# Graph layer on Trainium2: the sum with the mirror stays in PSUM, and the multiply by A is split by row half

## The chip, the cores and the metric

One core of a Trainium2 chip runs the kernel. The metric is the device time of one execution in microseconds (us). PE is the matrix engine (TensorE), DVE is VectorE, ACT is ScalarE, POOL is GpSimd and SP is the engine that issues the loads.

## The reference

For each of 8 graphs b, with N = 2048 nodes, C = 64 channels and R = 16:

```python
Ws = 0.5 * (W + swapaxes(W, -1, -2))          # W is adj, [8, 2048, 2048]
A = sigmoid(U @ U.T)                          # the same for every graph
K = Ws * A[None]
deg = maximum(K.sum(-1), 1e-12)
d = rsqrt(deg)
K = K * d[:, :, None] * d[:, None, :]
y = w_scale * einsum('bnm,bmc->bnc', K, x)
out = layernorm(x + y)                        # over the channels
```

All in float32. S below is (W + W transposed) times A, without the half and without d.

## The kernel before, in words

S is symmetric, so only its upper half is made: the 2048 x 2048 matrix is cut into 4 x 4 blocks of 512 x 512, and `UNITS` (near the top) lists the ten blocks on and above the diagonal, six off it and four on it. A unit has four chunks, one per 128 rows. A chunk is 128 x 512, and in the diagonal units 128 x 512, 384, 256 and 128. That makes 40 chunks (`CHUNKS`), taken in 20 pairs. The first two units have their place in `s_store` doubled over the parity of the graph; the other eight are overwritten in each graph.

For a pair m, PE turns the mirror block of W out of `w_ring` into two PSUM banks of `mirror` (`turn_pair`, L951 to L978, with 64 x 64 transposes; bank h holds the rows of half h). The banks of two pairs are kept (`MIRROR_PAIRS = 2`); a ring of 21 places per graph (20 pairs and one for the turned result y) says whose banks a pair takes over. DVE then adds the block of W itself (`add_mirror`, L644 to L662: PSUM and `w_ring` in, `s_store` out), and multiplies by A in place (`times_a`, L664 to L675: `s_store` and `a_store` in, `s_store` out), with the sums of its rows accumulated into `row_sums`. `row_halves` (L428) views 512 columns as two sets of alternate 64, `mirrored_chunk` (L444) the PSUM banks in the same order. DVE's order per pair is add, add, multiply, multiply. The semaphore `summed` counts the adds, `s_ready` the multiplies, `mirrored` the pairs that PE turned.

GpSimd adds the chunks up by column into `colacc` (L600, L609) behind `s_ready`. When the 40 chunks are done, PE sums `colacc` over the partitions (`sum_columns`, L980, the multiplies of L990), ScalarE copies the result (L842), PE turns it (L1000), and DVE makes the degrees from it and `row_sums` (L683), ScalarE the root d (L846), DVE the scaled x (L695 to L707).

The products of a graph come one step later. For the lower half PE turns tiles of `s_store` into `turned` (`turn_group`, L1023), ScalarE copies them to `back` (`copy_back`, L848 to L856; four slots), and PE multiplies x by both (`natural_product` L1042, `back_product` L1050). `back_used` counts the tiles of `back` that PE has used; DVE waits for it before it writes into `s_store` again, at the first chunk of each unit (L651 to L659). The layer norm of a graph comes in the step after that: DVE scales y (L715) behind pair 1, takes the mean behind pair 5 (L721) and the variance behind pair 9 (L727 to L731), GpSimd adds x, centres and squares between its column adds (L554 to L569), and ScalarE takes the root of the variance (L858) behind the copy of tile 13, in its program ahead of the copy of tile 14.

So there are ten steps b = 0 to 9; in step b the chunks of graph b are made, the products of graph b-1 run, and graph b-2 is normalised. The six steps 2 to 7 have all three. Steps 0 and 1 lack the later parts, and step 0 makes A as well (logits on PE, L942 and L944, and the sigmoid on ScalarE, L824). Steps 8 and 9 have no chunks.

PE's order in a step is written by hand in `ORDERS` (L265 to L283): `mN` turns pair N, `tN` turns the tiles of group N, `gN` is half a group of products, `y0` turns y, `a0` turns pair 0 of the next graph, `s0` and `s1` are the column sums and their turning. Every engine works off its queue in order, so what stands behind a waiting instruction waits too. In `middle`, a normal step, `s0` stands ahead of the last half group `g31`.

SP loads W into `w_ring`, four slots of 1 MB in two halves of 512 KB (L512 to L535): a mirror block may be overwritten when PE has turned it (`mirrored`), the other kind when DVE has added it (`summed`). An off-diagonal unit takes two slots, a diagonal one takes one.

Of the kernel before, what the change touches and what calls it, by code (L numbers as in the profile page):

```python
# [37 lines left out]
P = 128  # L38
# [200 lines left out]
def first_odd(groups):  # L239
# [51 lines left out]
def propagate(nc, x, adj, U, w_scale, out):  # L291
    with ExitStack() as ctx:
# [20 lines left out]
        row_sums = sbuf("row_sums", [P, NT, KB])  # L313
# [186 lines left out]

        @block.sync
# [114 lines left out]
        def _(dve):  # L616
# [183 lines left out]
        def _(act):  # L800
# [20 lines left out]
            for c, (_, I, J, k, _, width) in enumerate(CHUNKS):  # L821
                act.wait_ge(a_logits, c + 1)
                a0 = A_AT[I, J, k]
                act.activation(a_store[:, a0:a0 + width], logit_bank(c)[:, 0:width], ACT.Sigmoid)\  # L824
                    .then_inc(a_ready, 1)

# [10 lines left out]
            def copy_column_sums(p, parity):  # L837
# [4 lines left out]
                act.activation(back[:, back_slot(parity, 0), :], turned[:, 0, :], ACT.Copy).then_inc(col_copied, 1)  # L842

# [39 lines left out]
            def step(b, parity):  # L883
                p, q = b - 1, b - 2
                if not has(b, 1) and has(b, 2):
# [255 lines left out]
```

## Time and profile before

| | |
|---|---|
| median of 3 runs | 647.29 us (646.63 to 718.77) |
| the profiled execution | 647.62 us, span of its trace 645.8 us |
| DVE busy | 503.7 us |
| PE busy | 513.0 us |
| GpSimd busy | 382.5 us |
| mean granted TensorE clock | 0.85 |
| read from HBM | 138.54 MB |

The span goes from the first to the last instruction of the trace; the time of the execution has 1.8 us more around it. The line numbers (L674) are those of the kernel printed above. In a timeline row, the two numbers at the front are the start and the length in us, xN is the count of merged instructions, and the bracket at its end is the idle time ahead of it and whose work ended that. In a row by groups, the bar stands ahead of the busy us and the mean ns of one, then come the idle us in front of the group and what ended them.

### The profile page before, as it was taken

To read this page: it belongs to the slowest core of one execution; us is meant where nothing else is said; L and a number is where in the kernel's file an instruction comes from. 1 tells how busy PE (TensorE), PEld (TensorE's weight loads), DVE (VectorE), ACT (ScalarE), POOL (GpSimd) and SP (SyncE) were. 2 spreads that over 40 slices of the span, in tenths; PEclk is the share of its full clock that TensorE was granted. 3 is DMA by queue.
4 is the path that set the end of the run, shared out by engine and by line. 5 is a ranking of instruction groups with operands and counts; after the bars stand their busy time and mean duration, and the time that the engine had idled before them with its cause. 6 is when DMAs were issued, how large, how long until landed. Compare 5 with 4: busy or idle time off the path is not lost.

```text
span 645.8 us, 15557 instructions
## 1 busy us (share of the span) xinstructions
PE 513.0 (79%) x5702; PEld 267.2 (41%) x5702; DVE 503.7 (78%) x1096; ACT 177.7 (28%) x331; POOL 382.5 (59%) x296
## 2 busy tenths in 40 slices
PE   5899899749498794968769695988949786797983
PEld 4454355334253442524435352534425343443441
DVE  4999679979967995959969699679969699693122
ACT  4433333123132221322223221322212231233432
POOL 0795167656956477645876469663876468664100
PEclk9755899958889696997969788897969879797998
DMA  8898789667938496666957869485956769330101
GB/s 268 299 360 258 256 296 325 229 222 276 318 125 287 156 316 230 214 214 223 296 202 253 266 218 296 167 291 163 334 201 214 251 240 328 140 103 2 33 1 34
DMA packets 104985, 143.75 MB, mean 223 GB/s; under 512 B 39376, under 2 KB 39376, under 8 KB 104912
## 3 DMA queue, kind: packets, MB, share of 16 engines
q1 hardware_dynamic: 88208, 138.56, 63.3%
q10 hardware_dynamic: 16704, 4.20, 2.9%
q8 instruction: 48, 0.79, 0.5%
q14 instruction: 25, 0.20, 0.1%
HBM read 138.54 MB, written 4.19 MB: 221 GB/s over the span
## 4 chain that ended last, share of the span: by engine, by line
DVE 41%; PE 29%; issue 19%; POOL 5%; ACT 2%; DMA 2%; DVEq 1%; POOLq 0%; SPq 0%; ACTq 0%
DVE s_store L674 20%; DVE s_store L661 14%; PE y L1046 11%; POOL colacc L609 5%; PE turned L1038 4%; PE y L1054 4%; PE mirror L976 4%; PE turned L990 2%; DVE x_scaled L704 1%; DMA w_ring<-in_adj_dram 1%; ACT back L855 1%; DVE d_half L698 1%; DVE squares L727 1%; DVE sums L721 1%; PE turned L942 1%
## 5 line engine op out<-in xcount | busy, mean ns | idle before, releaser
L609 POOL TENSOR_TENSOR colacc<-colacc,s_store 128x512 f32<-128x512 f32 (+3 forms) x221 | 280.6, 1270 | 82.6 <-DVE s_store L674 66.0
L674 DVE SCALAR_TENSOR_TENSOR s_store<-s_store,a_store 128x512 f32<-128x512 f32 (+1 forms) x320 | 272.6, 887 | 1.1 <-ACT a_store L824 0.5
L661 DVE TENSOR_TENSOR s_store<-mirror,w_ring 128x512 f32<-128x512 f32 (+1 forms) x320 | 179.2, 600 | 76.4 <-PE y L1054 62.1
L1046 PE MATMUL y<-s_store,x_scaled 128*64 128x512 f32 (+3 forms) x640 | 221.8, 590 | 1.6 <-DVE x_scaled L704 1.5
L855 ACT ACTIVATE back<-turned 128x512 f32<-128x512 f32 x240 | 131.8, 595 | 259.5 <-PE turned L1038 256.8
L1054 PE MATMUL y<-back,x_scaled 128*64 128x512 f32 (+3 forms) x576 | 199.6, 564 | 0.0
L976 PE MATMUL mirror<-ident,w_ring 64*128 64x64 f32 x2176 | 117.1, 246 | 40.4 <-DVE s_store L661 21.0
L976 PEld LDWEIGHTS mirror<-ident,w_ring 64*128 64x128 f32 x2176 | 95.4, 154 | 117.1 <-issue 76.5
L1038 PE MATMUL turned<-ident,s_store 64*128 64x64 f32 x1920 | 93.3, 241 | 50.1 <-ACT back L855 48.6
L1038 PEld LDWEIGHTS turned<-ident,s_store 64*128 64x128 f32 x1920 | 77.9, 152 | 93.6 <-issue 59.1
L600 POOL TENSOR_TENSOR colacc<-s_store 128x512 f32<-128x512 f32 (+1 forms) x32 | 36.5, 1139 | 124.9 <-DVE s_store L674 122.7
L1046 PEld LDWEIGHTS y<-s_store,x_scaled 128*64 128x64 f32 x640 | 54.8, 147 | 60.2 <-issue 49.7
L1054 PEld LDWEIGHTS y<-back,x_scaled 128*64 128x64 f32 x576 | 51.2, 143 | 24.4 <-issue 19.6
L990 PE MATMUL turned<-colacc,ones 128*32 128x512 f32 x64 | 10.3, 716 | 20.4 <-POOL colacc L609 20.4
L674 DVE DVE_READ_ACCUMULATOR s_store<-s_store,a_store 128x1 f32 x320 | 24.9, 78 | 0.0
L741 DVE TENSOR_TENSOR w_ring<-mirror,d_scale 128x512 f32<-128x512 f32 x2 | 1.4, 692 | 29.8 <-PE mirror L1019 29.8
L860 ACT ACTIVATE rstd<-var_inv 128x16 f32<-128x16 f32 x7 | 1.5, 216 | 78.6 <-DVE var_inv L731 78.6
L554 POOL TENSOR_TENSOR res<-res,x_in 128x1024 f32<-128x1024 f32 x7 | 17.9, 2554 | 6.5 <-DVE res L715 6.5
L842 ACT ACTIVATE back<-turned 128x512 f32<-128x512 f32 x8 | 4.8, 597 | 54.5 <-PE turned L990 46.7
L569 POOL TENSOR_TENSOR res<-res,rstd 128x1024 f32<-128x1024 f32 x7 | 13.6, 1938 | 7.6 <-ACT rstd L860 7.6
L704 DVE TENSOR_TENSOR x_scaled<-x_in,d_half 128x512 f32<-128x512 f32 x16 | 16.3, 1062 | 1.0 <-DVE d_half L698 0.8
L562 POOL TENSOR_TENSOR res<-res,neg_mean 128x1024 f32<-128x1024 f32 x7 | 16.0, 2284 | 1.5 <-DVE neg_mean L723 1.5
(70 smaller groups left out, 205.2 us busy)
## 6 DMA issues: line engine op xcount, KB each, us to landing
w_ring<-in_adj_dram SPq DMA_DIRECT2D x256, 512.0 KB, 6.5
x_in<-in_x_dram SPq DMA_DIRECT2D x8, 512.0 KB, 6.2
out_dram<-res ACTq DMA_DIRECT2D x7, 512.0 KB, 11.9
out_dram<-w_ring ACTq DMA_DIRECT2D x4, 128.0 KB, 2.1
res<-in_L_gnn_U_dram SPq DMA_DIRECT2D x1, 128.0 KB, 3.9
w_col<-in_L_gnn_w_scale_dram ACTq DMA_DIRECT2D x1, 0.5 KB, 3.3
```

The source lines that it names most:

```text
L554: pool.tensor_tensor(res[:, :, :], res[:, :, :], x_in[parity][:, :, :], ALU.add).then_inc(x_added, 1)
L600: pool.tensor_tensor(acc, chunk0[:, width0 - width:width0], chunk, ALU.add)\
L609: pool.tensor_tensor(acc, acc, chunk, ALU.add).then_inc(cols_added, 1)
L661: dve.tensor_tensor(row_halves(s_store[:, at:at + width]), mirrored_chunk(parity, c), row_halves(w_blocks(m, k, col0 // P, KB)), ALU.add). ...
L674: dve.scalar_tensor_tensor(out=chunk, in0=chunk, scalar=1.0, in1=a_store[:, a0:a0 + width], op0=ALU.mult, op1=ALU.mult, accum_out=row_sums ...
L704: dve.tensor_tensor(half_rows(x_scaled[:, :, :], odd), half_rows(x_in[parity][:, :, :], odd), half(d_half, odd).rearrange("p l (k o) -> p ...
L855: act.activation(row_halves(back[:, back_slot(parity, n), 0:width]), half_blocks(turned[:, :, at:at + width // 2]), ACT.Copy).then_inc(bac ...
L976: last = pe.transpose(banks[:, h, at:at + H], w_ring[row_half(h), load % W_SLOTS, j, P * k:P * k + P], ident[row_half(h), row_half(h)])
L990: last = pe.matmul(turned[32 * J:32 * J + 32, 0, :], ones[:, :], colacc[:, J * SB:J * SB + SB], start=True, stop=not any(CHUNKS[c][2] == J ...
L1038: last = pe.transpose(turned[:, h, to:to + H], s_store[row_half(h), at:at + P], ident[row_half(h), row_half(h)])
L1046: pe.matmul(y[lane(J), J % 2, P * block0:SB], x_scaled[:, KB * I + k, :], s_store[:, at:at + SB - P * block0], start=first[J] == ("natural ...
L1054: product = pe.matmul(y[lane(I), I % 2, 0:P * blocks], x_scaled[:, KB * J + k, :], back[:, back_slot(parity, n), into:into + P * blocks], ...
```

## The change

`add_mirror` writes its sum back over the mirrored chunk in PSUM and no longer into `s_store`. `times_a` reads the sum from there, in two instructions per chunk, one per row half h (a PSUM bank each), and writes each half to its columns of `s_store`; each has its own place in `row_sums`, which is twice as wide. Only the second increments `s_ready`. The wait for `back_used` moves from the add to the multiply. The banks of a mirror pair are now in use until the multiply is done, so `turn_pair` and the turning of y wait on `s_ready` in place of `summed`. PE's orders `second`, `middle` and `last` are written anew; in `middle`, `s0` now comes behind `g31`. ScalarE takes the order of its copies from the same lists (the t items stand in the same sequence as before), and its sigmoids of step 0 become a function that is called at the start of that step.

The diff, cut to its core (the orders `second` and `last` change in the same way as `middle`, and `last` ends in `g31 s0 s1` before and after):

```diff
...
     "middle": """
-        m1 y0 m2 t0 t1 g0 g1 m3 t2 m4 g2 g3 t3 m5 g4 g5 m6 t4 g6 g7 m7 t5 g8 g9 t6 m8 g10 g11 m9 t7 g12 g13 m10
-        t8 g14 m11 g15 t9 g16 g17 t10 m12 g18 m13 g19 t11 m14 g20 g21 m15 t12 g22 m16 g23 m17 t13 g24 m18 g25
-        m19 t14 g26 a0 g27 t15 g28 g29 g30 s0 g31 s1""",
+        m1 y0 t0 m2 t1 g0 g1 m3 t2 g2 g3 m4 t3 g4 m5 g5 t4 m6 g6 g7 t5 m7 g8 g9 t6 g10 m8 g11 t7 m9 g12 g13 t8
+        m10 g14 g15 m11 t9 g16 g17 t10 g18 m12 m13 g19 t11 g20 m14 g21 m15 t12 g22 m16 g23 m17 t13 g24 g25 m18
+        m19 t14 g26 g27 a0 t15 g28 g29 g30 g31 s0 s1""",
...
-        row_sums = sbuf("row_sums", [P, NT, KB])
+        row_sums = sbuf("row_sums", [P, NT, 2 * KB])
...
             def add_mirror(b, parity, c):
 
-                u, I, J, k, col0, width = CHUNKS[c]
+                _, I, J, k, col0, _ = CHUNKS[c]
                 m = LOAD_OF[I, J]
                 if c % 2 == 0:
                     dve.wait_ge(mirrored, b * NP + c // 2 + 1)
                     dve.wait_ge(w_landed[m % W_SLOTS][k // 2], 16 * (b * (NL // W_SLOTS) + m // W_SLOTS + 1))
+                chunk = mirrored_chunk(parity, c)
+                dve.tensor_tensor(chunk, chunk, row_halves(w_blocks(m, k, col0 // P, KB)), ALU.add).then_inc(summed, 1)
+
+            def times_a(b, parity, c):
+
+                u, I, J, k, _, width = CHUNKS[c]
+                dve.wait_ge(summed, b * NC + c + 1)
+                if c == 0 and has(b, 1):
+                    dve.wait_ge(row_summed, b)
+                if isinstance(b, int) and b == 0:
+                    dve.wait_ge(a_ready, c + 1)
                 if k == 0:
 
 
@@ -657,22 +673,13 @@
                     elif u == 0:
                         if due(count := (b - 1) * NB):
                             dve.wait_ge(back_used, count)
-                at = S_AT[parity, I, J, k]
-                dve.tensor_tensor(row_halves(s_store[:, at:at + width]), mirrored_chunk(parity, c),
-                                  row_halves(w_blocks(m, k, col0 // P, KB)), ALU.add).then_inc(summed, 1)
-
-            def times_a(b, parity, c):
-
-                _, I, J, k, _, width = CHUNKS[c]
-                dve.wait_ge(summed, b * NC + c + 1)
-                if c == 0 and has(b, 1):
-                    dve.wait_ge(row_summed, b)
-                if isinstance(b, int) and b == 0:
-                    dve.wait_ge(a_ready, c + 1)
                 at, a0 = S_AT[parity, I, J, k], A_AT[I, J, k]
-                chunk = s_store[:, at:at + width]
-                dve.scalar_tensor_tensor(out=chunk, in0=chunk, scalar=1.0, in1=a_store[:, a0:a0 + width], op0=ALU.mult, op1=ALU.mult,
-                                         accum_out=row_sums[:, KB * I + k, J:J + 1]).then_inc(s_ready, 1)
+                for h in range(2):
+                    product = dve.scalar_tensor_tensor(
+                        out=row_halves(s_store[:, at:at + width])[:, h], in0=mirrored_chunk(parity, c)[:, h], scalar=1.0,
+                        in1=row_halves(a_store[:, a0:a0 + width])[:, h], op0=ALU.mult, op1=ALU.mult,
+                        accum_out=row_sums[:, KB * I + k, 2 * J + h:2 * J + h + 1])
+                product.then_inc(s_ready, 1)
...
+                groups = GROUPS if has(b, 0) else END_GROUPS
+                for kind, item in tensor_order(order_name(b)):
+                    if kind == "t":
+                        for n, placed in groups[item][1]:
+                            copy_back(p, 1 - parity, n, placed, groups[item][1][-1][0])
...
@@ -958,7 +970,7 @@
                 elif due(count := (b - step_before) * NC + 2 * n + 2):
-                    pe.wait_ge(summed, count)
+                    pe.wait_ge(s_ready, count)
                     waited = True
...
                     if kind == "y":
-                        pe.wait_ge(summed, b * NC + 2 if has(b, 0) else B * NC)
+                        pe.wait_ge(s_ready, b * NC + 2 if has(b, 0) else B * NC)
...
```

## Rows read from the trace of the kernel before

**Rows 1.** The page's busy times.

```profile
PE 513.0 (79%) x5702; PEld 267.2 (41%) x5702; DVE 503.7 (78%) x1096; ACT 177.7 (28%) x331; POOL 382.5 (59%) x296
```

**Rows 2.** The page's chain of waits, by engine.

```profile
DVE 41%; PE 29%; issue 19%; POOL 5%; ACT 2%; DMA 2%; DVEq 1%; POOLq 0%; SPq 0%; ACTq 0%
```

**Rows 3.** Groups by shape, whole span: busy us, mean ns, idle before.

```profile
L609 POOL TENSOR_TENSOR colacc<-colacc,s_store 128x512 f32<-128x512 f32 x141 | 216.1, 1532 | 51.7 <-DVE s_store L674 41.2
L674 DVE SCALAR_TENSOR_TENSOR s_store<-s_store,a_store 128x512 f32<-128x512 f32 x224 | 213.3, 982 | 1.1 <-ACT a_store L824 0.5
...
L661 DVE TENSOR_TENSOR s_store<-mirror,w_ring 128x512 f32<-128x512 f32 x224 | 144.8, 680 | 76.4 <-PE y L1054 62.1 <-PE mirror L976 13.2 <-DMA w_ring<-in_adj_dram 0.6
...
L674 DVE DVE_READ_ACCUMULATOR s_store<-s_store,a_store 128x1 f32 x320 | 24.9, 78 | 0.0
L674 DVE SCALAR_TENSOR_TENSOR s_store<-s_store,a_store 128x128 f32<-128x128 f32 x32 | 22.2, 695 | 0.0
L674 DVE SCALAR_TENSOR_TENSOR s_store<-s_store,a_store 128x256 f32<-128x256 f32 x32 | 21.4, 668 | 0.0
L674 DVE SCALAR_TENSOR_TENSOR s_store<-s_store,a_store 128x384 f32<-128x384 f32 x32 | 20.1, 629 | 0.0
...
L661 DVE TENSOR_TENSOR s_store<-mirror,w_ring 128x384 f32<-128x384 f32 x32 | 17.4, 543 | 0.0
...
L661 DVE TENSOR_TENSOR s_store<-mirror,w_ring 128x256 f32<-128x256 f32 x32 | 13.3, 415 | 0.0
...
L661 DVE TENSOR_TENSOR s_store<-mirror,w_ring 128x128 f32<-128x128 f32 x32 | 8.8, 276 | 0.0
```

**Rows 4.** The adds' line alone: duration in ns.

```profile
L661 DVE TENSOR_TENSOR s_store<-mirror,w_ring x320: 272/677/693, 13.2 to 578.3; 128x512 f32<-128x512 f32 x128, 128x256 f32<-128x256 f32 x32
```

**Rows 5.** Timeline of DVE in one step: start, us, instruction.

```profile
210.43 1.29 DVE L661 TENSOR_TENSOR s_store<-mirror,w_ring 128x512 f32<-128x512 f32 x2 [4.73 <-PE y L1054]
...
212.56 0.69 DVE L674 SCALAR_TENSOR_TENSOR s_store<-s_store,a_store 128x512 f32<-128x512 f32 x1
...
221.02 1.27 DVE L661 TENSOR_TENSOR s_store<-mirror,w_ring 128x512 f32<-128x512 f32 x2
...
225.28 2.45 DVE L674 SCALAR_TENSOR_TENSOR s_store<-s_store,a_store 128x512 f32<-128x512 f32 x1
...
251.24 0.25 DVE L731 RECIPROCAL var_inv<-var 128x16 f32<-128x16 f32 x1
257.92 1.15 DVE L661 TENSOR_TENSOR s_store<-mirror,w_ring 128x512 f32<-128x512 f32 x2 [6.43 <-PE y L1054]
```

**Rows 6.** Timeline of GpSimd (POOL) there.

```profile
206.89 1.26 POOL L609 TENSOR_TENSOR colacc<-colacc,s_store 128x512 f32<-128x512 f32 x1
...
224.82 2.36 POOL L554 TENSOR_TENSOR res<-res,x_in 128x1024 f32<-128x1024 f32 x1
```

**Rows 7.** Timeline of PE.

```profile
65.66 1.08 PE L990 MATMUL turned<-colacc,ones 128*32 128x512 f32 x4 [1.70 <-POOL colacc L609]
...
134.35 1.94 PE L990 MATMUL turned<-colacc,ones 128*32 128x512 f32 x8 [6.55 <-POOL colacc L609]
...
208.28 1.06 PE L990 MATMUL turned<-colacc,ones 128*32 128x512 f32 x8 [1.74 <-POOL colacc L609]
...
227.39 0.67 PE L976 MATMUL mirror<-ident,w_ring 64*128 64x64 f32 x16
...
229.86 0.71 PE L976 MATMUL mirror<-ident,w_ring 64*128 64x64 f32 x16
...
252.43 1.12 PE L1038 MATMUL turned<-ident,s_store 64*128 64x64 f32 x16 [5.20 <-ACT back L855]
...
283.05 1.07 PE L990 MATMUL turned<-colacc,ones 128*32 128x512 f32 x8 [1.90 <-POOL colacc L609]
...
583.88 1.06 PE L990 MATMUL turned<-colacc,ones 128*32 128x512 f32 x8 [2.46 <-POOL colacc L609]
```

**Rows 8.** Six us of a step: busy times, PEclk, DMA share, GB/s.

```profile
232.00:238.00 6.00, 4.94 (x69) 2.50 (x66) 5.89 (x13) 1.37 (x3) 4.22 (x4) 1.00 1.07 383
```

More of the change, by code:

```diff
@@ L268 @@
     "second": """
-        t0 m0 m1 t1 g0 g1 t2 g2 g3 t3 g4 m2 m3 g5 t4 g6 g7 t5 g8 m4 m5 g9 t6 g10 g11 t7 g12 g13 m6 m7 t8 g14 g15
-        t9 g16 g17 t10 m8 m9 g18 g19 t11 g20 g21 t12 g22 m10 m11 g23 t13 g24 m12 g25 m13 t14 g26 m14 g27 m15 t15
-        g28 m16 g29 m17 g30 g31 m18 m19 a0 s0 s1""",
+        t0 m0 m1 t1 g0 g1 t2 g2 g3 t3 g4 m2 g5 m3 t4 g6 g7 t5 g8 m4 g9 m5 t6 g10 g11 t7 g12 g13 m6 t8 g14 m7 g15
+        t9 g16 g17 t10 m8 g18 m9 g19 t11 g20 g21 t12 m10 g22 g23 m11 t13 g24 m12 g25 m13 t14 g26 g27 m14 m15 t15
+        g28 g29 m16 g30 m17 g31 m18 m19 a0 s0 s1""",
     "middle": """
-        m1 y0 m2 t0 t1 g0 g1 m3 t2 m4 g2 g3 t3 m5 g4 g5 m6 t4 g6 g7 m7 t5 g8 g9 t6 m8 g10 g11 m9 t7 g12 g13 m10
-        t8 g14 m11 g15 t9 g16 g17 t10 m12 g18 m13 g19 t11 m14 g20 g21 m15 t12 g22 m16 g23 m17 t13 g24 m18 g25
-        m19 t14 g26 a0 g27 t15 g28 g29 g30 s0 g31 s1""",
+        m1 y0 t0 m2 t1 g0 g1 m3 t2 g2 g3 m4 t3 g4 m5 g5 t4 m6 g6 g7 t5 m7 g8 g9 t6 g10 m8 g11 t7 m9 g12 g13 t8
+        m10 g14 g15 m11 t9 g16 g17 t10 g18 m12 m13 g19 t11 g20 m14 g21 m15 t12 g22 m16 g23 m17 t13 g24 g25 m18
+        m19 t14 g26 g27 a0 t15 g28 g29 g30 g31 s0 s1""",
     "last": """
-        m1 y0 m2 t0 t1 g0 g1 m3 t2 m4 g2 g3 t3 m5 g4 g5 m6 t4 g6 g7 m7 t5 g8 g9 t6 m8 g10 g11 m9 t7 g12 g13 m10
-        t8 g14 m11 g15 t9 g16 g17 t10 m12 g18 m13 g19 t11 m14 g20 g21 m15 t12 g22 m16 g23 m17 t13 g24 m18 g25
+        m1 y0 t0 m2 t1 g0 g1 m3 t2 g2 g3 m4 t3 g4 m5 g5 t4 m6 g6 g7 t5 m7 g8 g9 t6 g10 m8 g11 t7 m9 g12 g13 t8
+        m10 g14 g15 m11 t9 g16 g17 t10 g18 m12 m13 g19 t11 g20 m14 g21 m15 t12 g22 m16 g23 m17 t13 g24 g25 m18
         m19 t14 g26 g27 t15 g28 g29 g30 g31 s0 s1""",
@@ L499, in has, with order_name @@
             return not isinstance(b, int) or 0 <= b - lag < B
+        def order_name(b):
+            return ("first" if not has(b, 1) else "second" if not has(b, 2) else "end" if not has(b, 0) else
+                    "last" if not has(b, -1) else "middle")
         @block.sync
@@ L819, in _ @@
             act.wait_ge(table_loaded, 1)
[L821 to L825, printed above, removed]
             def copy_y(q, bank, done):
@@ L842, in copy_column_sums, with logistics @@
                 act.activation(back[:, back_slot(parity, 0), :], turned[:, 0, :], ACT.Copy).then_inc(col_copied, 1)
+            def logistics():
+                for c, (_, I, J, k, _, width) in enumerate(CHUNKS):
+                    act.wait_ge(a_logits, c + 1)
+                    a0 = A_AT[I, J, k]
+                    act.activation(a_store[:, a0:a0 + width], logit_bank(c)[:, 0:width], ACT.Sigmoid)\
+                        .then_inc(a_ready, 1)
             def root_degrees(p):
@@ L891, in step @@
                     return
+                if not has(b, 1):
+                    logistics()
                 if has(b, 2):
@@ L896, in step @@
                     root_degrees(p)
-                    for _, tiles in GROUPS if has(b, 0) else END_GROUPS:
-                        for n, placed in tiles:
-                            copy_back(p, 1 - parity, n, placed, tiles[-1][0])
+                groups = GROUPS if has(b, 0) else END_GROUPS
[3 more added lines that the diff above has]
+                            copy_back(p, 1 - parity, n, placed, groups[item][1][-1][0])
                             if n == ROOT_AT and has(b, 2):
@@ L1087, in step @@
                 groups = GROUPS if has(b, 0) else END_GROUPS
-                name = ("first" if not has(b, 1) else "second" if not has(b, 2) else "end" if not has(b, 0) else
-                        "last" if not has(b, -1) else "middle")
-                for kind, n in tensor_order(name):
+                for kind, n in tensor_order(order_name(b)):
                     if kind == "m":
```

## Prediction

> **What bounds the kernel now.** I read the page's busy shares first: PE 79%, DVE 78%, no engine full [rows 1]. The chain of waits puts 41% on DVE, 29% on PE and 19% on issue [rows 2]: the bound passes from one to the other. So I took one step of the pipeline, from one column-sum multiply on PE to the next, 208.28 to 283.05 us, 74.8 us [rows 7]; six of the eight such steps are alike, as (583.88 - 134.35) / 6 = 74.9.
>
> In such a step DVE stands idle twice [rows 5]: 4.73 us before the adds of pair 0, which wait for the last back product of the step before (PE issues it behind the column sums, and those wait for GpSimd's tail [rows 6]), and 6.43 us before those of pair 10, which wait for products too. These hang on a loop: ScalarE takes the root of the variance before its next copy; DVE finishes the variance at 251.24 + 0.25 us; PE, which has waited 5.20 us for that copy, goes on at 252.43 [rows 7]. With some 0.8 us of smaller gaps DVE is idle about 12.0 and busy 62.8 us a step.
>
> The busy time is not all work. The same multiply of 128x512 takes 0.69 us at 212.56 and 2.45 us at 225.28, and ends at 227.7, half a microsecond (its own columns) after GpSimd's add of 224.82 + 2.36 = 227.2 [rows 5, 6]. Over the whole trace multiplies of 512 columns average 982 ns, against 680 for the add of the same size, and those of 384, 256 and 128 columns 629, 668 and 695 against 543, 415 and 276 [rows 3]. The adds, with one operand in PSUM and one in SBUF, are never held: their maximum is 693 ns [rows 4]. The multiplies read both operands from SBUF, as GpSimd's adds do. Held time: 224 x 0.302 + 32 x (0.086 + 0.253 + 0.419) = 91.9 us, 11.5 a step.
>
> **The change part by part.**
> *The multiply's first operand moves to PSUM.* It then has the operand places of the add that is never held, so I take all 11.5 us a step away. The ends are 0 (still held) and 11.5. GpSimd's 512-column add averages 1532 ns [rows 3], and 1.26 us where DVE stands idle (206.89 [rows 6]): it gets lighter by 0.27 each, which keeps its tail from growing while DVE hurries.
> The Trainium skill (SBUF — State Buffer, "Who interferes with whom") says that a DVE instruction with at most one SBUF input does not contend with GpSimd and one with two does; by that rule the whole held time goes, and the trace agrees for the adds, with 693 ns at most; no row of before shows a multiply out of PSUM.
> *One multiply becomes two.* 40 more multiplies a step. Two unblocked adds take 1.29 us, each 0.68 long, so the second starts 0.61 after the first [rows 5]; columns cost (680 - 543) / 128 = 1.07 ns each, 0.55 for 512, so 0.06 is fixed. With the accumulator read (78 ns, mostly covered [rows 3]) I take 0.08 per added piece, between 0.06 and 0.06 + 0.08 = 0.14: 3.2 us a step (2.4 to 5.6). The wider row-sum reduction adds 64 columns, 0.07.
> The Trainium skill speaks against this part: Perfetto Trace Analysis, "Optimizing Scalar/DVE Operations", puts about 60 ns on each DVE instruction on SBUF and about 125 on PSUM. By it the step would carry 40 x 0.125 for the new pieces and 40 x 0.065 for the multiplies that move, 7.6 us in place of 3.2; the add's 0.06 with a PSUM input does not bear it out.
> *The add writes PSUM.* No row shows DVE writing there. Ends: nothing gained or lost, and the fixed part twice, +0.06 x 40 = 2.4 us. I take 0, the add's own row being nearest.
> DVE's work per step: 62.8 - 11.5 + 3.2 + 0.1 = 54.6.
> *The mirror pair is held until the multiply.* PE's transposes of pair n+2 now wait for s_ready of pair n. A full pair takes DVE 2 x 0.61 + 4 x (0.27 + 0.08) = 2.6 us; the transposes may start when pair n is done and are wanted 2.6 us later. They take about 0.6, and m plus two product halves 2.47 (227.39 to 229.86), so m, t, g, g come to 3.05 [rows 7]. PE's slack falls from 3.1 us (one more multiply, 1.2, and a pair of 2.4, less 0.6) to 2.0. Queued behind such an m are the products, and behind them the back_used that DVE wants.
> The turning of y waits for pair 0's multiply in place of its add; it sits behind m1, which comes later than either: 0.
> *The orders.* The last product now precedes the column sums, and back_used is asked for at the multiply, so pair 0 of the next step is added and multiplied without the 4.73 us wait. ScalarE's rewritten loop issues the same copies in the same order: 0. Loads are triggered at the same events: 0, but see the rival.
>
> **The sum.** I lay a step out along its loop. T is the end of DVE's last multiply.
> 1. The column sums start at T + 1.5 by GpSimd's tail (one add of 1.26 behind the last multiply; before, at 206.89 + 1.26, it was T + 2.4 with T = 210.43 - 4.73 = 205.70), but PE, with its products now ahead of them, comes only at T + 3.0.
> 2. Column sums 1.06, ScalarE's copy 0.7, turning them 0.5, transposes m1 0.7: pair 1 is there at T + 6.0. DVE has done pair 0 by T + 2.7 and idles 3.3.
> 3. From there to pair 2's adds: adds 1.2, degrees 0.6, multiply 1.4, then d, x_scaled and the scaling of y, 3.9: 7.1. (Before, 210.43 to 221.02 took 10.6, of it 2.4 for pair 0, so 8.2; I take 1.1 off because GpSimd holds d and x_scaled less.) Pair 2, 2.6. Wait for m3, which sits behind two product halves at the low clock, 1.4. Seven pairs 18.6, mean 1.4, variance 1.6. Together 32.7; the variance is ready at T + 38.7.
> 4. Root, one copy and PE's wake-up 1.0 (before: 0.94).
> 5. PE then has all from t8 to the last product. It did this from 252.43 to 281.1, 28.7 us (283.05 less the 1.90 it waited), with one group half left behind the sums (0.9) and pair 10 mostly done before (0.6): 30.0 with waits of 0.3 taken off. In it DVE works on pairs 10 to 19, 20.4 us with the split, waits 5.8 for pair 10's products and 2.1 for m12, and ends 2.9 before PE.
> The loop: 3.0 + 32.7 + 1.0 + 30.0 = 66.7, and from DVE's side 54.6 + 3.3 + 1.4 + 5.8 + 2.1 = 67.2, less some rounding. I take 66.7: 8.2 less than 74.9.
> Six such steps: -49. The step from 65.66 to 134.35 has no variance; PE waits there 6.55 us for GpSimd behind DVE, so DVE is its bound: -11.5 + 3.3 + 2 of new waits = -6.2. The first 65.7 us: the logit multiplies run on PE at 0.5 clock and pace it once DVE speeds up; I take -3.7 of the 8 that the held time offers. The last 61.9 us hold no adds: 0. The total is -49 - 6 - 4 = -59. The profiled execution took 647.6 us (span 645.8 and 1.8 around it), beside a median of 647.3: I forecast 588.
>
> **The rivals.**
> *PE's lateness forms a convoy (slower).* If each full pair's transposes come only after mult, then t, g, g, m in a row, a pair costs 3.65 in place of 2.6, 12 full pairs 12.6 us a step: 79.3, +4.4 a step, about 678 with the ends. It decides from 0.41 us of added wait per pair (8.2 / 20). For it: PE already waits 0.2 to 2 us at adds, and PE's work is near DVE's. Against: PE needs 3.05 per group but there are only 16 groups to 20 pairs, and the orders spread m among the halves.
> *The multiply stays held.* If PSUM on one side does not free it, DVE keeps 11.5 us and pays 3.2: 74.9 + 3.3 - 4 (pair 0's wait) + 2 (ring) = 76 or so, 656 in all. Against: the adds' maximum.
> *The loads become the bound.* Off the diagonal a unit takes 2.1 MB per two pairs, 5.3 us: 396 GB/s, where the busiest 6 us showed 383 at a DMA share of 1.07 [rows 8]. The four units after the first would take 5.5 or more and lose their slack: +2 to 3 a step, 607.
> *The loop is shorter still.* If PE keeps full clock through t8 and m3 is not late, 30.0 becomes 27 and 1.4 goes, with pair 1 earlier: 61 to 62 a step, 557.
>
> **How the numbers follow.** The forecast holds 0.68 with its neighbourhood of 570 to 606; the shorter loop 0.12, the loads 0.11, the convoy 0.05, the multiply still held 0.04. The low end, 556, is the shorter loop; the high end, 634, is a step of 73 (66.7 + 2.4 each for PSUM writes and the upper piece cost + 1.5 of lateness), which leaves the last two rivals out. A measurement here tells about 2%, 13 us. Faster by over 2%: the first three, 0.91, less 0.03 for several small losses at once, 0.88; within 2%: the multiply still held (656) and part of that 0.03, 0.05; slower: the convoy and the rest, 0.07.
>
> **What would show it.** Right: both halves of the multiply at a minimum near their mean (about 415 ns for 256 columns) with GpSimd running; GpSimd's 512-column add down to about 1.3 us; steps of 65 to 69 us between column sums; DVE's wait at pair 10 still there (4 to 6 us), that at pair 0 gone and one of about 3 at pair 1 in its place; pairs 3 to 9 without gaps over 0.5. Wrong: multiplies still up to 2 us; DVE idle before most adds, released by PE's transposes; PE waiting on w_ring loads by more than 3 us a step.

## The result, and the profile after

| | before | changed |
|---|---|---|
| median, us | 646.96 (645.97 to 718.77) | 594.06 (593.81 to 595.24) |
| ratio to before, 95% interval | | 0.9191 [0.9172, 0.921] |
| span of the profiled execution, us | 645.8 | 592.0 |
| mean granted TensorE clock | 0.850 | 0.876 |

The change makes the kernel 8.1% faster, 53 us; the forecast was 588, within 556 to 634. The ratios and their intervals leave out runs in a slower state of the chip, such as the 718.77 us of the kernel before; the medians and ranges given in us hold all runs. The page of the changed kernel, busy times and chain by engine, answers to [rows 1, 2]:

```profile
PE 500.4 (85%) x5702; PEld 263.9 (45%) x5702; DVE 445.1 (75%) x1736; ACT 177.2 (30%) x331; POOL 330.3 (56%) x296
...
PE 63%; DVE 24%; issue 9%; ACT 3%; DMA 1%; DVEq 0%; ACTq 0%
```

DVE is busy 58.6 us less, GpSimd 52.2 us less (382.5 to 330.3), PE 12.6 less. The chain now runs mostly over PE (63%, before 29%). The groups by shape over the whole span answer to [rows 3], with the multiplies now at L678, the adds at L657 and GpSimd's column adds at L614:

```profile
L614 POOL TENSOR_TENSOR colacc<-colacc,s_store 128x512 f32<-128x512 f32 x141 | 180.2, 1278 | 60.9 <-DVE s_store L678 50.6
...
L678 DVE SCALAR_TENSOR_TENSOR s_store<-mirror,a_store 128x256 f32<-128x256 f32 x448 | 162.9, 416 | 18.5 <-PE y L1066 17.6 <-ACT a_store L849 0.5 <-DVE row_sum L687 0.4
L657 DVE TENSOR_TENSOR mirror<-mirror,w_ring 128x512 f32<-128x512 f32 x224 | 146.3, 692 | 67.4 <-PE mirror L988 62.8 <-issue 4.4
...
L678 DVE DVE_READ_ACCUMULATOR s_store<-mirror,a_store 128x1 f32 x640 | 52.6, 82 | 0.0
...
L678 DVE SCALAR_TENSOR_TENSOR s_store<-mirror,a_store 128x192 f32<-128x192 f32 x64 | 20.2, 353 | 0.0
...
L678 DVE SCALAR_TENSOR_TENSOR s_store<-mirror,a_store 128x128 f32<-128x128 f32 x64 | 15.8, 284 | 0.0
...
L678 DVE SCALAR_TENSOR_TENSOR s_store<-mirror,a_store 128x64 f32<-128x64 f32 x64 | 11.7, 221 | 0.0
...
L736 DVE TENSOR_SCALAR var<-squares 128x16 f32<-128x16 f32 x7 | 6.7, 954 | 0.2
```

and the line of the multiplies by itself, duration min/median/max in ns, answers to [rows 4]:

```profile
L678 DVE SCALAR_TENSOR_TENSOR s_store<-mirror,a_store x640: 218/414/425, 14.7 to 527.7; 128x256 f32<-128x256 f32 x128, 128x128 f32<-128x128 f32 x32
```

The reader is to see three things. No multiply is held any more: of 640 the longest is 425 ns, where one of before took 2.45 us. GpSimd's column add of 512 columns takes 1278 ns on average where it took 1532, so it had been held as well. And the add, which now writes PSUM, takes 692 ns for 680.

DVE's timeline of one step, from one column-sum multiply (195.94) to the next (263.67), answers to [rows 5]:

```profile
196.08 0.42 DVE L678 SCALAR_TENSOR_TENSOR s_store<-mirror,a_store 128x256 f32<-128x256 f32 x1 [1.22 <-PE y L1066]
...
198.90 1.30 DVE L657 TENSOR_TENSOR mirror<-mirror,w_ring 128x512 f32<-128x512 f32 x2 [1.35 <-PE mirror L988]
...
207.71 0.41 DVE L678 SCALAR_TENSOR_TENSOR s_store<-mirror,a_store 128x256 f32<-128x256 f32 x1
208.05 0.07 DVE L678 DVE_READ_ACCUMULATOR s_store<-mirror,a_store 128x1 f32 x1
208.05 0.41 DVE L678 SCALAR_TENSOR_TENSOR s_store<-mirror,a_store 128x256 f32<-128x256 f32 x1
...
209.70 1.30 DVE L657 TENSOR_TENSOR mirror<-mirror,w_ring 128x512 f32<-128x512 f32 x2 [0.54 <-PE mirror L988]
...
231.61 1.07 DVE L736 TENSOR_SCALAR var<-squares 128x16 f32<-128x16 f32 x1
232.72 0.25 DVE L738 RECIPROCAL var_inv<-var 128x16 f32<-128x16 f32 x1
235.81 1.16 DVE L657 TENSOR_TENSOR mirror<-mirror,w_ring 128x512 f32<-128x512 f32 x2 [2.84 <-PE mirror L988]
239.43 0.42 DVE L678 SCALAR_TENSOR_TENSOR s_store<-mirror,a_store 128x256 f32<-128x256 f32 x1 [2.46 <-PE y L1066]
...
244.69 1.16 DVE L657 TENSOR_TENSOR mirror<-mirror,w_ring 128x512 f32<-128x512 f32 x2 [2.69 <-PE mirror L988]
```

and PE's, with the column sums that bound the steps, to [rows 7]:

```profile
64.42 1.89 PE L1002 MATMUL turned<-colacc,ones 128*32 128x512 f32 x8 [0.45 <-issue]
...
129.17 1.93 PE L1002 MATMUL turned<-colacc,ones 128*32 128x512 f32 x8 [3.81 <-DVE s_store L678]
...
195.94 1.07 PE L1002 MATMUL turned<-colacc,ones 128*32 128x512 f32 x8
...
233.91 1.12 PE L1050 MATMUL turned<-ident,s_store 64*128 64x64 f32 x16 [5.72 <-ACT back L863]
...
263.67 1.06 PE L1002 MATMUL turned<-colacc,ones 128*32 128x512 f32 x8
...
530.58 1.07 PE L1002 MATMUL turned<-colacc,ones 128*32 128x512 f32 x8 [0.60 <-issue]
```

The steps 2 to 7 take (530.58 - 129.17) / 6 = 66.9 us on average, before 74.9. In the step shown DVE has its large idle times at pair 0's multiply (1.22), pair 1's add (1.35), at pair 10 (2.84 before the add and 2.46 before the multiply) and at pair 12 (2.69). Two half multiplies follow each other 0.34 us apart (207.71, 208.05).

The six steps are less alike than before (there 73.9 to 76.2 us): they take 66.8, 67.7, 71.8, 66.5, 64.2 and 64.5 us in turn. The longest, the one after the step shown, starts with 4.45 us in which DVE is idle before the adds of pair 0, and the profile names nothing that ended this wait:

```profile
265.67 1.30 DVE L657 TENSOR_TENSOR mirror<-mirror,w_ring 128x512 f32<-128x512 f32 x2 [4.45 <-issue]
```

The trace of each version of the changed kernel below has such a wait once too, at the start of the same step (4.3 to 5.4 us), and that of the kernel before with the new orders one of 3.7; the kernel before waits there for products, as in its other steps. The cause stays open. The other five steps average 65.9 us. The last two ran at a granted clock of 0.95 and 0.92, the four before them at 0.86 to 0.90.

### The profile page after: what moved, and what is told of

Its sections match the earlier page's. It is cut to its first block, busy times and chain, and to the rows that moved or that the text cites. A ratio compares the mean times of both kernels' runs of the same rounds, so it can differ in the third digit from the quotient of the medians.

```text
span 592.0 us, 16229 instructions
## 1 busy us (share of the span) xinstructions
PE 500.4 (85%) x5702; PEld 263.9 (45%) x5702; DVE 445.1 (75%) x1736; ACT 177.2 (30%) x331; POOL 330.3 (56%) x296
## 4 chain that ended last, share of the span: by engine, by line
PE 63%; DVE 24%; issue 9%; ACT 3%; DMA 1%; DVEq 0%; ACTq 0%
PE y L1058 25%; PE mirror L988 12%; DVE s_store L678 10%; PE turned L1050 9%; PE y L1066 8%; DVE mirror L657 7%; PE turned L1002 2%; PE y L954 2%; PE turned L954 1%; DVE x_scaled L711 1%; ACT back L863 1%; PE y L956 1%; PE turned L956 1%; DVE squares L734 1%; DVE var L736 1%
## 5 line engine op out<-in xcount | busy, mean ns | idle before, releaser
L614 POOL TENSOR_TENSOR colacc<-colacc,s_store 128x512 f32<-128x512 f32 (+3 forms) x221 | 236.3, 1069 | 104.7 <-DVE s_store L678 88.5
L657 DVE TENSOR_TENSOR mirror<-mirror,w_ring 128x512 f32<-128x512 f32 (+1 forms) x320 | 181.2, 612 | 67.4 <-PE mirror L988 62.8
L678 DVE SCALAR_TENSOR_TENSOR s_store<-mirror,a_store 128x256 f32<-128x256 f32 (+3 forms) x640 | 205.7, 377 | 18.5 <-PE y L1066 17.6
L1066 PE MATMUL y<-back,x_scaled 128*64 128x512 f32 (+3 forms) x576 | 197.4, 551 | 0.0
L988 PE MATMUL mirror<-ident,w_ring 64*128 64x64 f32 x2176 | 115.9, 247 | 15.9 <-DVE s_store L678 10.3
L1050 PE MATMUL turned<-ident,s_store 64*128 64x64 f32 x1920 | 90.9, 237 | 43.7 <-ACT back L863 37.4
L1050 PEld LDWEIGHTS turned<-ident,s_store 64*128 64x128 f32 x1920 | 76.1, 148 | 90.1 <-issue 60.4
L678 DVE DVE_READ_ACCUMULATOR s_store<-mirror,a_store 128x1 f32 x640 | 52.6, 82 | 0.0
L559 POOL TENSOR_TENSOR res<-res,x_in 128x1024 f32<-128x1024 f32 x7 | 16.6, 2368 | 6.3 <-DVE res L722 6.3
L849 ACT ACTIVATE a_store<-y 128x512 f32<-128x512 f32 (+1 forms) x20 | 11.5, 576 | 14.3 <-PE y L956 14.3
```

Source lines behind the costliest of these rows:

```text
L614: pool.tensor_tensor(acc, acc, chunk, ALU.add).then_inc(cols_added, 1)
L657: dve.tensor_tensor(chunk, chunk, row_halves(w_blocks(m, k, col0 // P, KB)), ALU.add).then_inc(summed, 1)
L678: product = dve.scalar_tensor_tensor(out=row_halves(s_store[:, at:at + width])[:, h], in0=mirrored_chunk(parity, c)[:, h], scalar=1.0, in1 ...
L988: last = pe.transpose(banks[:, h, at:at + H], w_ring[row_half(h), load % W_SLOTS, j, P * k:P * k + P], ident[row_half(h), row_half(h)])
L1050: last = pe.transpose(turned[:, h, to:to + H], s_store[row_half(h), at:at + P], ident[row_half(h), row_half(h)])
L1066: product = pe.matmul(y[lane(I), I % 2, 0:P * blocks], x_scaled[:, KB * J + k, :], back[:, back_slot(parity, n), into:into + P * blocks], ...
```

## The experiments

Each ran beside the kernel before on the same chip. Ratios are to that, with the 95% interval. They came in three sets, and the median of the kernel before was 644.8 us beside the first (the four that undo parts of the change), 646.1 beside the second (whole multiplies, and the late root in both kernels) and 644.9 beside the third (the other four).

### Undoing parts of the change

**The changed kernel with PE's old orders.**

```diff
-ORDERS = { ... the new second, middle, last ... }
+ORDERS = { ... those of the kernel before ... }
```

> The changed kernel with PE's old orders. Theory (the gain is mostly the held time that the multiply from PSUM loses): 605 to 620 us, with the split multiplies at 415 ns and no more, and DVE's wait at pair 0's multiply back because the last products stand behind the column sums again. Rival (the gain comes from the new orders): 635 or more.

Measured: 598.6 us, ratio 0.928 [0.9251, 0.9308]. The groups of its trace:

```profile
L678 DVE SCALAR_TENSOR_TENSOR s_store<-mirror,a_store 128x256 f32<-128x256 f32 x448 | 163.0, 416 | 43.9 <-PE y L1066 43.1 <-ACT a_store L849 0.5 <-DVE row_sum L687 0.4
L657 DVE TENSOR_TENSOR mirror<-mirror,w_ring 128x512 f32<-128x512 f32 x224 | 146.3, 692 | 41.1 <-PE mirror L988 35.3 <-issue 4.4 <-DMA w_ring<-in_adj_dram 1.3
```

The halves are as short as in the changed kernel, and its steps 2 to 7 average (532.22 - 128.61) / 6 = 67.3 us. DVE waits 43.1 us for products at its multiplies where the changed kernel waits 17.6, but 35.3 us for the mirror where that waits 62.8: one wait for the other. So the new orders are worth about 1% (0.928 against 0.9191 and, run again, 0.9169), and the time came out under the 605 to 620 that I expected of this kernel. The gain is nearly all there without them. (This kernel keeps the later release of the mirror banks, the wait for `back_used` at the multiply and ScalarE's rewritten loop, so it shows what these and the place of the operand bring together.)

**The kernel before with the new orders alone.**

```diff
-ORDERS = { ... the old second, middle, last ... }
+ORDERS = { ... the new ones ... }
```

> The kernel before with the new orders alone; the sum still goes to s_store and the multiply is whole. Theory (held time): 635 to 650 us, multiplies of 512 columns still near 980 ns, the 4.7 us wait at pair 0 shorter but given back at pair 1. Rival (the orders are the gain): 600 to 615.

Measured: 639.4 us, ratio 0.991 [0.9884, 0.9936], some 1% again.

```profile
L674 DVE SCALAR_TENSOR_TENSOR s_store<-s_store,a_store 128x512 f32<-128x512 f32 x224 | 206.9, 953 | 1.1 <-ACT a_store L824 0.5
...
L661 DVE TENSOR_TENSOR s_store<-mirror,w_ring 128x512 f32<-128x512 f32 x224 | 144.8, 680 | 75.4 <-PE y L1054 38.0 <-PE mirror L976 31.5 <-issue 3.7
```

The multiplies are held nearly as before (953 ns on average, before 982), and DVE's wait for products falls from 62.1 to 38.0 us while its wait for the mirror rises from 13.2 to 31.5: what is saved at pair 0 is largely given back at the pairs after it, as expected.

**The kernel before with the late release of the mirror banks.**

```diff
                 elif due(count := (b - step_before) * NC + 2 * n + 2):
-                    pe.wait_ge(summed, count)
+                    pe.wait_ge(s_ready, count)
...
                     if kind == "y":
-                        pe.wait_ge(summed, b * NC + 2 if has(b, 0) else B * NC)
+                        pe.wait_ge(s_ready, b * NC + 2 if has(b, 0) else B * NC)
```

> The kernel before, old orders, but PE's transposes and the turning of y wait for the multiply (s_ready) where they waited for the add. It is the price of the longer hold alone. My estimate of 1 us a step: 650 to 660. Rival (a convoy of late transposes): 670 or more, with DVE idle before most adds.

Measured: 649.0 us, ratio 1.0048 [1.0026, 1.0071]: 3 us by the ratio and 4 by the medians, less than my 1 us a step and just under the range of 650 to 660. Who waited for whom (us in all, times, the longest):

```profile
PE mirror L976 <- DVE s_store L674: 51.4, 56, 3.4
...
PEld mirror L976 <- DVE s_store L674: 44.4, 38, 2.4
...
DVE s_store L661 <- PE mirror L976: 22.0, 21, 3.2
```

PE now waits 51.4 and 44.4 us for the multiplies (it waited 21.0 and 33.4 for the adds before), but DVE waits only 22.0 us for the mirror, before 13.2. PE's lateness stays inside the two pairs of buffering, with multiplies that were still held. The convoy doesn't form.

**The kernel before with the multiply split, operands still in SBUF** (`row_sums` is twice as wide here too).

```diff
...
-                chunk = s_store[:, at:at + width]
-                dve.scalar_tensor_tensor(out=chunk, in0=chunk, ..., accum_out=row_sums[:, KB * I + k, J:J + 1]).then_inc(s_ready, 1)
+                for h in range(2):
+                    half_chunk = row_halves(s_store[:, at:at + width])[:, h]
+                    product = dve.scalar_tensor_tensor(out=half_chunk, in0=half_chunk, ...,
+                        accum_out=row_sums[:, KB * I + k, 2 * J + h:2 * J + h + 1])
+                product.then_inc(s_ready, 1)
```

> The kernel before with each multiply in two halves, both operands still in SBUF. If the gain is the place of the operand, this is slower than before: 3.2 us a step of added pieces, two thirds of them on the path, and each half can be held on its own: 660 to 680. Rival (two short multiplies are held less than one long one): 630 to 645, with the two halves together under 982 + 78 ns on average.

Measured: 716.9 us, ratio 1.1097 [1.107, 1.1125]. It is slower by far more than I expected. Its groups:

```profile
L675 DVE SCALAR_TENSOR_TENSOR s_store<-s_store,a_store 128x256 f32<-128x256 f32 x448 | 278.4, 671 | 1.1 <-ACT a_store L828 0.5
...
L609 POOL TENSOR_TENSOR colacc<-colacc,s_store 128x512 f32<-128x512 f32 x141 | 185.0, 1312 | 99.8 <-DVE s_store L675 99.8
...
L675 DVE SCALAR_TENSOR_TENSOR s_store<-s_store,a_store 128x192 f32<-128x192 f32 x64 | 39.4, 650 | 0.0
...
L675 DVE SCALAR_TENSOR_TENSOR s_store<-s_store,a_store 128x128 f32<-128x128 f32 x64 | 24.3, 414 | 0.0
L675 DVE SCALAR_TENSOR_TENSOR s_store<-s_store,a_store 128x64 f32<-128x64 f32 x64 | 23.3, 398 | 0.0
```

A half of 256 columns averages 671 ns, where out of PSUM it takes 416. Held time by shape, against the changed kernel's halves: 448 x 0.255 + 64 x (0.297 + 0.130 + 0.177) = 153 us, where the whole multiplies were held 91.9. How it comes about shows in one place of its DVE and GpSimd timelines:

```profile
221.82 0.41 DVE L675 SCALAR_TENSOR_TENSOR s_store<-s_store,a_store 128x256 f32<-128x256 f32 x1
...
222.17 1.48 DVE L675 SCALAR_TENSOR_TENSOR s_store<-s_store,a_store 128x256 f32<-128x256 f32 x1
```

```profile
222.06 1.30 POOL L609 TENSOR_TENSOR colacc<-colacc,s_store 128x512 f32<-128x512 f32 x1 [0.80 <-DVE s_store L675]
```

The half that starts at 222.17 runs to 223.65, 0.3 us after GpSimd's add (222.06 + 1.30 = 223.36). I read it so: a boundary between two short multiplies is one more place where GpSimd's add can go first, and then DVE stands for the whole of it; only this one place was followed in the trace. GpSimd is the winner: its add falls from 1532 to 1312 ns. So the two halves of the change can't be priced one by one from before: the split alone costs 72 us, and moving the operand away from SBUF, with the waits that move with it, then brings 118 (716.9 to 598.6). I had kept the held time and the price of the pieces apart as independent terms, which holds only where nothing is held.

**The changed kernel with whole multiplies, row sums left out.**

```diff
-                for h in range(2):
-                    product = dve.scalar_tensor_tensor(... [:, h] ..., accum_out=...)
-                product.then_inc(s_ready, 1)
+                dve.tensor_tensor(row_halves(s_store[:, at:at + width]), mirrored_chunk(parity, c),
+                                  row_halves(a_store[:, a0:a0 + width]), ALU.mult).then_inc(s_ready, 1)
```

> The changed kernel with each chunk multiplied in one tensor_tensor out of PSUM, which leaves the row sums out. It takes the split and the accumulator read away. By my 0.08 us for each of 40 pieces, 3.2 us less DVE work a step, about half of it on the loop that sets the step: 580 to 586 us. If a piece costs the skill's 125 ns on PSUM: 7.6 less work a step and 570 or under. If the split is off the path: 592 or more.

Measured: 578.9 us (573.9 to 584.3), ratio 0.8914 [0.8844, 0.8984]. Its multiply:

```profile
L677 DVE TENSOR_TENSOR s_store<-mirror,a_store 128x512 f32<-128x512 f32 x224 | 144.0, 677 | 18.6 <-PE y L1062 17.8 <-ACT a_store L845 0.5 <-DVE row_sum L683 0.4
```

and that line by itself, duration min/median/max in ns:

```profile
L677 DVE TENSOR_TENSOR s_store<-mirror,a_store x320: 277/676/693, 14.6 to 513.9; 128x512 f32<-128x512 f32 x128, 128x256 f32<-128x256 f32 x32
```

This is the test of the operand's place without the split: of 320 whole multiplies out of PSUM none takes more than 693 ns, the same maximum as the adds have, where from SBUF the 512-column ones averaged 982. (It is a plain multiply, without the accumulator of the two kernels.) DVE is busy 415.8 us where the changed kernel has 445.1: 29.3 / 8 = 3.7 us a step for split and accumulator reads, 0.09 a piece, against my 3.2. The Trainium skill's figure of about 125 ns for DVE on PSUM (Perfetto Trace Analysis, "Optimizing Scalar/DVE Operations") gives an estimate of 40 x 0.125 = 5.0 us for these pieces. The 7.6 in my expectation was wrong for this run: it also counts 2.6 for the move to PSUM, which this kernel does not undo. Steps 2 to 7 average (517.26 - 127.95) / 6 = 64.9 us for 66.9, so a little over half of it lay on the path. The median lies 1 us under the range of 580 to 586 that I gave; the interval of the ratio stands for 571 to 580 us and only touches it.

### The loop through the variance

```diff
-ROOT_AT, STORE_AT = 13, 26
+ROOT_AT, STORE_AT = 17, 26
...
-                            if n == ROOT_AT and has(b, 2):
+                            if n == (ROOT_AT if has(b, 0) else 13) and has(b, 2):
                                 root_variance(q)
```

In the changed kernel:

> The changed kernel with the root of the variance moved behind the copy of tile 17 in ScalarE's program (steps 2 to 7; it was behind tile 13). Theory (PE's 5.7 us wait at t8 and through it DVE's 5.3 at pair 10 are on the loop): PE goes on at once, 3.5 to 5 us less a step, 564 to 573 us. Rival (PE's or DVE's own work is the bound and the wait only moves to another place): 588 or more.

Measured: 566.8 us, ratio 0.8744 [0.867, 0.8817]; in the third set, 568.5 us, ratio 0.8805 [0.8755, 0.8854]:

> The changed kernel with the late root again, for its time beside the others of this chip: 560 to 570, some 27 us under the changed kernel. If the earlier difference came from the chip and not from the edit, it is under 10 us.

In the kernel before:

> The kernel before with the same later root. Theory (the loop through the root set the step before as well): DVE's 6.4 us wait at pair 10 shrinks by 4 to 5, 617 to 625 us. Rival: 640 or more.

Measured: 621.3 us, ratio 0.9617 [0.9564, 0.9671]. All are in the ranges of the loop: one line in ScalarE's program is worth some 25 us in either kernel (24.3 in the changed one and 24.8 in the one before, each by medians beside the kernel that it changes; the ratios 0.9191 and 0.8744, of different sets, would make it 29), so the loop of step 4 of my sum set the time before and after. A step of the changed kernel with the late root shows what is left (PE, then DVE, in its later run):

```profile
226.36 0.53 PE L988 MATMUL mirror<-ident,w_ring 64*128 64x64 f32 x10 [1.94 <-DMA w_ring<-in_adj_dram]
```

```profile
233.72 1.17 DVE L657 TENSOR_TENSOR mirror<-mirror,w_ring 128x512 f32<-128x512 f32 x2 [2.30 <-PE mirror L988]
```

PE no longer waits for the copy (5.7 us), but 1.9 us for a load, and DVE still waits 2.3 us at pair 12 for m12. The last run of this set adds to the late root that m12 is turned earlier, in `middle` and in `last`:

```diff
-... g15 m11 t9 g16 g17 t10 g18 m12 m13 g19 ...
+... g15 m11 t9 g16 g17 m12 t10 g18 m13 g19 ...
```

> The late root, and in the orders of steps 2 to 7 the transposes m12 moved ahead of t10 and g18, since DVE waits 2.3 to 2.7 us at pair 12 for them. If that wait is on the loop now: 1.0 to 1.5 us less a step than the late root alone, 555 to 562. If m12, which must wait for pair 10's multiply, only stops PE's queue there, or the loads bound the step: the same as the late root alone within 3 us, or slower.

Measured: 565.7 us, with single runs from 558.9 to 576.2, beside 561.2 to 569.1 for the late root alone. Two of its four runs (558.9 and 560.3) are quicker than all five of the late root alone and lie in the range of the account in which the wait is on the path; the other two (571.2 and 576.2) are slower than all five. In its trace, the quickest run, the wait of 2.3 us has become one of 1.26 a little later (237.04), and the steps average (497.08 - 128.99) / 6 = 61.3 us for 62.3. That speaks for a part of the wait being on the path, but the scatter leaves no ratio with an interval, so it is not shown. The late root is the version that beats both kernels: 568.5 us beside 592.8 of the changed kernel on the same chip.

### Why step 0 gained so little

> The changed kernel again, on one chip with the next three. Every account of the change gives 591 to 597 us; it is the level that the others are set against.

Measured: 592.8 us, ratio 0.9169 [0.9117, 0.9221], the level for this comparison.

Step 0 ends at 64.42 us where it ended at 65.66 [rows 7]. PE's timeline in it: transposes of a pair, the first of four logit multiplies, the next pair's transposes.

```profile
30.83 1.45 PE L988 MATMUL mirror<-ident,w_ring 64*128 64x64 f32 x16
32.22 0.61 PE L954 MATMUL turned<-back 96*128 96x512 bf16 x1
...
33.84 1.46 PE L988 MATMUL mirror<-ident,w_ring 64*128 64x64 f32 x16
```

and the windows 16 to 32 us of both traces (busy us of PE, PEld, DVE, ACT, POOL with counts, then PEclk, DMA share, GB/s), of the kernel before:

```profile
16.00:32.00 16.00, 13.31 (x120) 6.96 (x116) 15.07 (x34) 6.87 (x13) 11.18 (x8) 0.80 0.84 295
```

and of the changed kernel, with its next window below it:

```profile
16.00:32.00 16.00, 14.52 (x110) 7.74 (x106) 13.51 (x52) 6.40 (x11) 9.50 (x8) 0.57 0.80 265
32.00:48.00 16.00, 16.00 (x110) 8.26 (x107) 14.28 (x60) 6.39 (x13) 13.20 (x13) 0.50 1.01 348
```

From one pair's transposes to the next are 3.01 us, with no gap. PE's granted clock is already 0.57 in this window, where before it was 0.80; from 32 to 64 us it is 0.50 in both. There PE is the full engine of the changed kernel (16.00 of 16 us, DVE 14.28), where DVE was that of the kernel before (16.00, PE 15.35). At 0.50, the lower of its levels (1.2 GHz), PE's own work of a pair is longer than DVE's 2.6 us.

```diff
                 pe.matmul(out, u_t_left[0:2 * PARTS * R, rows], u_t_right[0:2 * PARTS * R, columns],
-                          start=True, stop=False)
-                pe.matmul(out, u_t_left[0:PARTS * R, rows], u_t_low[0:PARTS * R, columns],
-                          start=False, stop=True).then_inc(a_logits, 1)
+                          start=True, stop=True).then_inc(a_logits, 1)
```

> The changed kernel without the second logit multiply of each chunk in step 0 (it leaves out the low part of the logits). Theory (PE paces step 0 of the changed kernel: 16 transposes of 1.39 us at half clock and four logit multiplies of 0.54 make its 3.01 us a pair, where DVE needs 2.6): PE needs 1.9 us a pair, DVE becomes the bound, 12 x 0.4 + 4 x 0.5 = 7 us less, 585 to 589 in all and 57 to 58 for step 0. Rival (step 0 fell short for DVE's or the loads' sake): within 2 us of the changed kernel.

Measured: 589.6 us, ratio 0.9123 [0.9071, 0.9174], 3.2 us less than the changed kernel. Its PE ends step 0 here:

```profile
58.53 1.08 PE L1000 MATMUL turned<-colacc,ones 128*32 128x512 f32 x4 [1.45 <-POOL colacc L614]
```

That is 58.5, against 64.66 in the changed kernel's second trace: 6.1 us less where I expected 7: PE did pace step 0. But of these only 3.2 arrive at the end, and the total lies half a microsecond above the range of 585 to 589. The next bound in step 0 is DVE, as the expectation had it: in the window 32 to 48 us of this kernel it is busy 15.81 of 16 us. The loads are close behind (DMA share 1.05, 387 GB/s), and the two short waits of DVE near there, 0.2 us each, are for them:

```profile
32.00:48.00 16.00, 12.19 (x102) 6.26 (x100) 15.81 (x77) 6.21 (x14) 13.25 (x14) 0.50 1.05 387
```

and the steps after it are longer: step 1 takes 66.0 us for 65.1, step 2 68.0 for 66.9. Why they are longer was not tried.

## Why the prediction was right, and where it was off

**The held time.** I took all of it away, 11.5 us a step, and no multiply of the changed kernel is held. Three runs carry this: with the operand in PSUM and the old orders the kernel takes 598.6 us, with new orders and the operand in SBUF 639.4, and whole multiplies out of PSUM are not held either (693 ns at most). The rule of the Trainium skill that I set beside it (SBUF — State Buffer, "Who interferes with whom") says the same, and here a run for the multiply itself now stands behind it, 425 ns at most.

**The pieces.** 0.34 us from half to half is 0.27 of columns and 0.07 on top; I took 0.08. The Trainium skill's figure of about 125 ns per DVE instruction on PSUM (Perfetto Trace Analysis, "Optimizing Scalar/DVE Operations") isn't borne out as a price in a row of such instructions: the measured price of the new pieces is 3.7 us a step, where 40 x 0.125 gives 5.0. The move to PSUM, for which I worked out 2.6 from it, shows no price: a half of 256 columns takes 0.41 us unheld from SBUF (221.82 in the split kernel) and 0.416 out of PSUM. The add into PSUM costs 12 ns more in its own length (692 for 680), the two in a row 1.28 to 1.30 for 1.27 to 1.29, so my 0 stands within some 0.01 us per add.

**The loop.** Laid against the step of 195.94 to 263.67:

| stretch | forecast, us | measured, us |
|---|---|---|
| column sums start after DVE's last multiply | 3.0 | 2.5 |
| column sums to pair 1 turned | 3.0 | 2.9 |
| pair 1 to the variance | 32.7 | 34.1 (198.86 to 232.97) |
| variance to t8 | 1.0 | 0.9 |
| t8 to the next column sums | 30.0 | 29.8 |
| the step | 66.7 | 67.7; mean of six 66.9 |

The last four measured stretches sum to 67.7; the forecast's sum to 66.7. The stretch that was forecast too short is the one with the normalisation's small instructions. The scaling of the mean and of the variance took 0.97 and 1.07 us (231.61), each on 128x16, where over the trace of before they averaged 0.175. They now run while GpSimd adds, and end with one of its adds: the variance's ends at 231.61 + 1.07 = 232.68, GpSimd's third of the six below at 228.71 + 3 x 1.33 = 232.70 if they are equally long:

```profile
228.71 7.99 POOL L614 TENSOR_TENSOR colacc<-colacc,s_store 128x512 f32<-128x512 f32 x6
```

My sum had them at their unheld length. It had also taken 1.1 us off because GpSimd would hold d and x_scaled less: the scaling of d took 0.86 us for 1.23, but x_scaled 2.26 for 2.27. These misses, 1.7 + 0.5 us, were in part made up by shorter waits (0.98 us in place of 1.4) and shorter pairs. DVE's busy time in the six steps averages 54.6 us, as forecast; since the pieces and the small instructions cost more than my terms, others must have cost less, so this agreement is in part luck.

**The waits.** I forecast 3.3 us at pair 1, 1.4 at pair 3, 5.8 at pair 10 and 2.1 at pair 12. Measured: 1.22 at pair 0's multiply and 1.35 at pair 1, 0.54, 5.30, 2.69. That pair 0 would be multiplied without a wait was wrong: PE comes to the last product, g31, later than DVE to that multiply. My own sum had it: it brings PE to the column sums, and so its last product, only at T + 3.0, and yet lets DVE multiply pair 0 before that. It changes little, since pair 1 waits that much less.

**Steps 0 and 1.** These are the terms that were mis-sized. Step 0: forecast -3.7, measured -1.2, because PE at half clock needs 3.01 us a pair. I had named PE as the pace and still given back nearly half of the held time. Step 1: forecast -6.2, measured 64.75 for 68.69, -3.9. I had used the mean held time of a step, but step 1 has less. The groups of before in 66 to 134 us:

```profile
L674 DVE SCALAR_TENSOR_TENSOR s_store<-s_store,a_store 128x512 f32<-128x512 f32 x31 | 26.7, 891 | 0.1
L661 DVE TENSOR_TENSOR s_store<-mirror,w_ring 128x512 f32<-128x512 f32 x30 | 19.4, 682 | 5.7 <-PE mirror L976 5.7
```

give 28 x (0.891 - 0.680) = 5.9 for 512 columns and 2.7 for the narrow ones, 8.6 and not 11.5; and DVE waits more for the mirror in the changed kernel (64 to 129 us), 8.7 us for 5.7, 3.0 more where I had put 2:

```profile
L657 DVE TENSOR_TENSOR mirror<-mirror,w_ring 128x512 f32<-128x512 f32 x32 | 20.9, 694 | 8.7 <-PE mirror L988 8.7
```

These two would make the step 2.9 + 1.0 = 3.9 us longer than forecast; it is 2.3, and where the rest came back was not taken apart.

In the traces, the two terms and the six others, which gained 48.1 us for 49.2, add up to 2.5 + 2.3 + 1.1 = 5.9, less 0.5 that the last stretch gained (61.4 for 61.9), about the distance from 588 to 594. The close mean of the six is in part luck: one of them holds the 4.45 us that nothing in my sum stands for, and the last two are 2.5 us shorter than the mean.

**The rivals.** The convoy needed 0.41 us of lateness per pair; the late release alone cost 3 to 4 us in all. The loads were not the bound of the changed kernel: its PE waits for them too little to appear among its larger waits. With the loop cut they came up again (1.9 us in the step above, 13.0 us in all; in the kernel before PE had waited 15.0 us for them). The shorter loop, 61 to 62 us a step, is not what the change gave; the late root, which takes away the wait for ScalarE's copy, gives (501.25 - 127.72) / 6 = 62.3.

## What to carry to other kernels

Before pricing a change to a DVE instruction in a kernel where GpSimd adds out of SBUF at the same time, compare its mean with that of a like one of the same size which reads one operand from PSUM: where the means differed here and the durations were scattered, the surplus was GpSimd's, and it went with the place of the operand and not with the work. Price a split only together with the place of its operands: the same split cost 72 us with both in SBUF, and 0.07 to 0.09 us apiece with one in PSUM. And when two engines are each some 78% busy, lay one step out along the loop of waits: here a single small instruction of a third engine, put four copies too early in its program, was worth half as much as the whole change.

## What I had not expected of the hardware

- Splitting an SBUF-to-SBUF multiply made DVE wait longer in sum, not shorter: 153 us of held time in place of 91.9, while GpSimd's add became 0.22 us shorter.
- Single-input instructions on 16 columns are held too. Over the trace of the changed kernel the variance's scaling averages 954 ns over 7, before 175, and the one in the step shown took 1.07 us, somewhat under the 1.28 us of one of GpSimd's adds.
- The clock of TensorE fell earlier in step 0 of the faster kernel (0.57 for 0.80 in 16 to 32 us), so that part of the gain of DVE was lost to PE there.
